# Indirect DMAs in groups of four: which group's landing the issuing engine waits for

## What was changed

Four indirect DMAs are a group. Before, POOL issued a group and then waited until the group ahead of it had landed. Now it waits until the group that it has just issued has landed. This holds for the 56 groups of scatters (24 of batch 0, 32 of batch 1) and the 56 of gathers (24 and 32).

```diff
@@ scatters
                             out=xs[b], out_offset=bass.IndirectOffsetOnAxis(ap=slots[:, c:c + 1], axis=0),
                             in_=x1r[:, t, :], in_offset=None).then_inc(d_scat[b][k // GROUP], 16)
                         n = t - FIRST[b] * CT
-                        if k == GROUP - 1 and n:
-                            pool.wait_ge(d_scat[b][1], 16 * GROUP * n)
-                        elif k == K - 1:
-                            pool.wait_ge(d_scat[b][0], 16 * GROUP * (n + 1))
+                        if k % GROUP == GROUP - 1:
+                            pool.wait_ge(d_scat[b][k // GROUP], 16 * GROUP * (n + 1))
@@ gathers
                         gather(c, i, k).then_inc(d_gat[c][k % 2], 16)
 
 
-                    if k:
-                        pool.wait_ge(d_gat[c][(k - 1) % 2], 16 * CT * ((k + 1) // 2))
+                    pool.wait_ge(d_gat[c][k % 2], 16 * CT * (k // 2 + 1))
```

## What the kernel has to compute

```python
def ffn(x, gate_w, gate_bias, Wg, Wu, Wd, Sg, Su, Sd):
    rw = route(x, gate_w, gate_bias)        # (tokens, 64): 8 weights not zero
    expert_out = vmap(lambda g, u, d: mlp(x, g, u, d))(Wg, Wu, Wd)
    routed = einsum('eth,te->th', expert_out, rw)
    return routed + mlp(x, Sg, Su, Sd)      # mlp: silu(x@g.T) * (x@u.T) @ d.T

x = layernorm(x + attn(x, ...))             # norm, convolution, scan, gated MLP
x = layernorm(x + ffn(x, ...))
```

## Baseline

| | us |
|---|---|
| median of 3 runs | 746.78 (743.49 to 748.08) |
| the profiled execution's own time | 743.75 |
| its span in the profile | 742.0 |
| busy: PE | 590.9 |
| busy: DVE | 474.1 |
| busy: POOL | 461.9 |
| busy: ACT | 321.8 |
| scatters on POOL (L486), 224 of them | 227.6 |
| gathers on POOL (L497), 224 of them | 219.8 |

### One profiled run, no edit

The page is one execution under the profiler, slowest core; times in us unless marked ns, Lnnn a source line. Parts: engine busy times, 40 slices in busy tenths (PEclk is TensorE's granted clock), DMA queues, the critical chain, the costliest instruction groups (busy, mean ns, idle before and its releaser), DMA issues.

```text
span 742.0 us, 12374 instructions
## 1 busy us (share of the span) xinstructions
PE 590.9 (80%) x3408; PEld 473.9 (64%) x3409; DVE 474.1 (64%) x1192; ACT 321.8 (43%) x629; POOL 461.9 (62%) x471
## 2 busy tenths in 40 slices
PE   2888768887669979999990999899999999996000
PEld 1554555555535569999990899899997666663000
DVE  5468985999672226766761467766667659688523
ACT  6587617675532214555550355455553532221200
POOL 6100017777777777777776077777742777777773
PEclk9999998999759979999996899999999999999555
DMA  7999951111112226777751788788867221121321
GB/s 256 414 403 243 366 217 47 51 47 50 51 49 81 80 81 194 226 225 225 223 149 49 216 219 225 203 223 230 227 179 239 67 80 51 51 53 50 94 54 57
DMA packets 123816, 115.91 MB, mean 156 GB/s; under 512 B 10967, under 2 KB 110127, under 8 KB 123311
## 3 DMA queue, kind: packets, MB, share of 16 engines
q1 hardware_dynamic: 109446, 86.14, 37.4%
q0 software_dynamic: 14336, 29.39, 13.0%
HBM read 52.58 MB, written 62.91 MB: 156 GB/s over the span
## 4 chain that ended last, share of the span: by engine, by line
PE 36%; POOL 33%; issue 12%; DVE 12%; ACT 3%; DMA 3%; POOLq 0%; DVEq 0%; SPq 0%; ACTq 0%
POOL xs_dram L486 31%; PE GU L786 8%; PE OT L806 6%; PE GU L849 5%; PE GU L850 5%; PE XT L858 5%; PE HT L795 3%; PE XT L775 3%; POOL arena L497 3%; DMA arena<-os_dram,slots 2%; DVE arena L1214 2%; DVE x_all L1465 1%; ACT arena L895 1%; DVE arena L1222 1%; DVE arena L1216 1%
## 5 line engine op out<-in xcount | busy, mean ns | idle before, releaser
L486 POOL DMA_INDIRECT xs_dram<-x1r,slots x224 | 227.6, 1016 | 156.9 <-DVE slots L1316 87.4
L497 POOL DMA_INDIRECT arena<-os_dram,slots x224 | 219.8, 981 | 107.5 <-issue 63.7
L786 PE MATMUL GU<-wgu_sb,arena 128*128 x704 | 123.1, 319 | 0.0
L1416 DVE TENSOR_TENSOR mlpw_sb<-GU,mlpw_sb 128x352 f32<-128x352 f32 x88 | 46.2, 525 | 104.5 <-ACT mlpw_sb L1050 94.6
L786 PEld LDWEIGHTS GU<-wgu_sb,arena 128*128 128x128 f32 x704 | 107.9, 194 | 0.8 <-issue 0.5
L806 PE MATMUL OT<-wd_sb,arena 88*128 x704 | 94.8, 278 | 0.9 <-ACT ol L1060 0.9
L1060 ACT ACTIVATE ol<-OT 128x512 f32<-128x512 f32 x88 | 52.6, 597 | 83.7 <-PE OT L806 83.7
L806 PEld LDWEIGHTS OT<-wd_sb,arena 88*128 88x128 f32 x704 | 86.0, 192 | 3.0 <-issue 1.9
L1465 DVE SCALAR_TENSOR_TENSOR x_all<-arena,wk,x_all 128x128 f32<-128x128 f32 x224 | 63.4, 344 | 31.6 <-DMA arena<-os_dram,slots 31.0
L775 PE MATMUL XT<-ident,arena 128*128 128x128 f32 x352 | 55.0, 280 | 20.4 <-DMA arena<-xs_dram 18.7
L1043 ACT ACTIVATE arena<-XT 128x512 f32<-128x512 f32 x88 | 52.2, 593 | 29.1 <-PE XT L775 29.1
(11 more groups left out here) (186 smaller groups left out, 910.4 us busy)
## 6 DMA issues: line engine op xcount, KB each, us to landing
arena<-xs_dram SPq DMA_DIRECT2D x88, 256.0 KB
os_dram<-ol SPq DMA_DIRECT2D x88, 256.0 KB, 2.7
xs_dram<-ol SPq DMA_DIRECT2D x4, 3072.0 KB, 56.6
xs_dram<-ol SPq DMA_DIRECT2D x4, 2560.0 KB, 17.4
wgu_sb<-wgu_dram SPq DMA_DIRECT2D x1, 5632.0 KB
xs_dram<-x1r,slots POOLq DMA_INDIRECT x224, 2.3
arena<-os_dram,slots POOLq DMA_INDIRECT x224, 2.5
wd_sb<-wd_dram SPq DMA_DIRECT2D x1, 2816.0 KB
```

What stands on the lines that cost most here:

```text
L486: g.indirect_dma_start(out=xs[b], out_offset=bass.IndirectOffsetOnAxis(ap=slots[:, c:c + 1], axis=0), in_=x1r[:, t, :], in_offset=None).th ...
L497: return g.indirect_dma_start(out=gbuf[:, c % 2, i, k, :], out_offset=None, in_=os[batch_of(c)], in_offset=bass.IndirectOffsetOnAxis(ap=sl ...
L786: ins = mm(GU[:, 2 * r + i // 2, (i % 2) * 2 * I:(i % 2 + 1) * 2 * I], xg[:, r, i * P:(i + 1) * P], wgu_sb[:, bass.ds(at[i], 2 * I)], star ...
```

## Measured

Change in run time: +20.2%.

The change makes the kernel slower: 896.68 us median (895.2 to 900.0) against 746.88 us of the kernel before in the same runs, a ratio of 1.2019 with a 95% interval of 1.1994 to 1.2045. The profiled execution after has a span of 896.5 us.

The account below looks back on a forecast made before the run. POOL's indirect DMA issue was taken to bound the kernel in the scatters and batch 1's gathers: 746.8 + 107 (64 scatters, 43 batch 1 gathers, 0 for batch 0's) + 3 for late scatters = 857 us, range 836 to 884.

Parts of the forecast that it names:

- the wait behind a group cost nothing: POOL before the change: issues follow each other with 0.30 us between, since the group ahead has long landed.
- a group waits for the landing of its last DMA: POOL after the change: the next group starts 2.23 us behind the fourth DMA's start for a scatter, 2.51 for a gather.
- the way that was named as the strongest to be wrong: POOL's issues last 0.97 us only because others are in flight; each 0.3 us shorter would keep the time near 747.
- All scatters of both batches lie on the path: All 56 scatter groups, 24 of batch 0 and 32 of batch 1, count towards the time: 64 us.
- The step that the growth of batch 0's gathers, 34 us, would be taken up by POOL's idle time: Batch 0's gathers: 34 us of growth vanish in idle time of 19.68 us behind and 20.17 ahead of them.
- The size of batch 0's gather growth: Batch 0's gathers on POOL: 24 groups at 1.4 us each, 34 us.
- the quiet row that was read for them: Profile row for gathers: landing 2.51 us behind the start, from which 1.4 us a group was taken.
- The other two terms: Scatters of both batches, 56 groups at 1.15 us, 64 us; batch 1's gathers, 31 groups at 1.4 us, 43 us.
- the upper bound: Scatter groups: 0.3 us more than the 1.0 us gain, if the usual gap comes again behind the release.
- another 3 for late landings: Scatters that land late under load: a few us more, entered as 3 us in the sum.

## Review

### Why the forecast was right in kind and too small

The forecast was 857 us, in a range of 836 to 884, and 896.68 us was measured: slower, as was said, but by 150 us where 110 had been forecast.

The main cause of the measured time is that POOL, which issues all 448 indirect DMAs one after the other, now stands still for the rest of each group's landing. From first to last scatter it needs 371.65 us in place of 296.08, for the gathers of batch 0 and what follows them 171.83 in place of 144.19, for those of batch 1 210.47 in place of 162.04. With the new wait in the scatters alone the kernel took 823.33 us, in batch 0's gathers alone 774.87, in batch 1's alone 792.2, against 744.15 us of the kernel before beside them: 79.2, 30.7 and 48.1 us more, 158.0 in all, where the whole change cost 149.8. TensorE's mean granted clock fell as well, from 0.915 to 0.849 in the profiled executions, but the stretch from the last scatter to the first gather, which runs through TensorE, took 21.1 us both times.

What held:

- Before, the wait behind a group cost nothing: POOL's issues followed each other with about 0.30 us between them, at the end of a group too.
- After, a group waits for the landing of its last DMA. An issue did not get shorter in return, the way that was named as the strongest to be wrong: the 224 scatters were busy for 224.3 us against 227.6, the gathers for 218.7 against 219.8.
- All scatters of both batches lie on the path. With the scatters alone changed, the last of them was issued 78 us later, and the program ended 79.2 us later.

What failed:

- The step that the growth of batch 0's gathers, 34 us, would be taken up by POOL's idle time, 19.68 us behind them and 20.17 ahead of them. The idle ahead of batch 0's gathers is no slack. It is the time from the last scatter, of batch 1, through the first load and tiles of batch 1 on TensorE to the last stores of batch 0, and it moves along: last scatter to first gather took 21.14 us before and 21.11 after, and with the scatters alone changed POOL still stood idle for 21.30 us. Only the idle behind could take something: the 20.63 us from batch 0's last gather to batch 1's first became 4.14, so 16.5 us were taken up. Of the 34 us of the forecast that would have left 17.5. This term was forecast as 0, and is 27.6 us by the two traces, 30.7 with the change in these gathers alone: the largest part of the 40 us that were missing.
- The size of batch 0's gather growth, 34 us, was short as well: first to last issue took 167.7 us in place of 123.6, 44.1 more, of which 16.5 were taken up and 27.6 were left. Over the first 14 waits the growth is 30.1 us, 2.15 each; over the other 9 it is 14.0 us, 1.56 each, as in quiet. While the experts run at full pace, these gathers land later than the quiet row that was read for them, which stood at the end of the program. The other DMAs in flight were given no price for gathers.
- The other two terms were right in mechanism and small in size. For a scatter group 1.15 us had been forecast, the middle of 1.0 and of 1.3, which holds if the usual gap of 0.30 us comes again behind the release. In quiet the idle before the next group is 1.53 to 1.56 us where it was 0.30, about 1.25 more, so the upper bound was nearly right, and the gap does come again (0.27 us between a landing and the next issue in the chain of waits). With the late landings it is 75.6 us over 55 waits, 1.37 us each, against 64 us and another 3 for late landings in the forecast; no run shows those 3 by themselves. For batch 1's gathers it is 48.4 us over 31 groups, 1.56 us each, against 1.4.

Whether batch 0's gathers delayed the end by POOL's own time or by holding VectorE in its sums, and so the experts (whose end moved to 670.4 us), was open from the trace. With chunk 2's sums moved behind the experts these ended at 653.2 us, and the time was 898.01 us, unchanged: POOL's own line suffices for the delay.

What stays open: why gathers land later while the experts run. The trace after shows what goes with it. The rows give a window, us, busy us of PE, its weight loads, VectorE, ScalarE and POOL, then granted clock, DMA share and GB/s; the first window is from batch 0's first gather to batch 1's first, the next two cut it behind the 14th group of gathers, and the last is from batch 1's first gather on:

```profile
502.98:674.81 171.83, 150.11 (x1106) 143.63 (x1104) 94.81 (x219) 72.42 (x139) 93.89 (x97) 0.93 0.66 179
502.98:604.00 101.02, 98.41 (x792) 96.72 (x791) 67.45 (x147) 51.11 (x100) 55.52 (x56) 1.00 0.76 204
604.00:670.67 66.67, 47.57 (x309) 44.78 (x308) 25.79 (x67) 20.14 (x40) 37.41 (x40) 0.84 0.51 142
674.81:896.50 221.69, 111.69 (x261) 71.73 (x260) 108.89 (x295) 39.85 (x73) 124.79 (x128) 0.76 0.19 55
```

The DMA engines are busy for 0.76 of the time up to 604 us, where the gathers land late. They are busy for 0.51 up to 670.67 us, where the experts still run but are held up by VectorE's sums, which wait for the gathers themselves (PE is busy for 47.57 of 66.67 us), and the gathers land almost as in quiet; behind that it is 0.19. So the late landings go with DMA traffic and not with the experts as such. No run took that traffic away while the gathers were made to wait, so this cause is argued and not shown.

### What to carry to other kernels

A wait for the DMA just issued puts its landing into the line of the engine that issues; a wait for the group ahead lets a whole group of issues (5.1 us here) cover a landing of 2.3 to 3.2 us (medians), and was free. Where an engine issues without a break between two points of the chain, count such a wait at every group, as idle after minus idle before, and take the landing from the stretch in question, not from a quiet one.

Idle time ahead of a stretch is slack only if what ends it stays where it is when the work before it grows. Follow the releaser back: if it hangs on the same work that gets longer, as batch 0's last stores hung on batch 1's last scatter through in-order engines that reach two quads ahead, the idle moves and takes nothing up.

### What the runs showed of the hardware

How much the landing differs at the same size of 64 KB (128 rows of 512 bytes) was not expected. The views of the two DMA lines give minimum, median and maximum from issue to landing, in us, after the change. All scatters:

```profile
DMA to landing us min/median/max: 2.2/2.3/4.0
```

The first 56 gathers of batch 0, its other 40, and all gathers of batch 1:

```profile
DMA to landing us min/median/max: 2.6/3.2/4.2
...
DMA to landing us min/median/max: 2.4/2.6/3.7
...
DMA to landing us min/median/max: 2.4/2.5/5.1
```

The same gather instruction needs 3.2 us in the median while the DMA engines are busy for 0.76 of the time, 2.6 at 0.51 and 2.5 at 0.19; the one gather of 5.1 us is batch 1's first. The Trainium skill, on the page "DMA: Bandwidth & Descriptors", section "Anatomy of one DMA — SWDGE (gpsimd) path", gives 2.0 us plus bytes over 436e3 for one DMA on this path, an estimate of 2.15 us for 64 KB; the scatters' 2.2 us at the least and 2.3 in the median agree. It also calls HBM the heaviest target of the write receipt. Here the scatters, which write to DRAM, land sooner (2.3 us) than the gathers, which write to SBUF (2.5 us in quiet). The two differ in what they read as well, so no run here shows the receipt by itself; in this kernel the gather, which reads DRAM, is the dearer one.

An indirect DMA's row in POOL's timeline ends long before its data are there: 0.95 us against a landing of 2.5 us from the same start. The Trainium skill says so too, on the page "Perfetto Trace Analysis", section "DMA Instruction — SWDGE (GPSIMD)": the profiler's end is that of descriptor generation, not of the data's movement. What the wait of this change adds is the part behind that end.
